# Contiguous blocks for the FP4 quantisation, weights stored by column group, squares on ScalarE, and two diagonal key tiles in one attention step

**Trace summary.** The page is one execution under the profiler, slowest core; times in us unless marked ns, Lnnn a source line. Parts: engine busy times, 40 slices in busy tenths (PEclk is TensorE's granted clock), DMA queues, the critical chain, the costliest instruction groups (busy, mean ns, idle before and its releaser), DMA issues.

```text
span 3610.3 us, 45069 instructions; the slowest of 8 cores (3555.6 to 3610.3 us)
## 1 busy us (share of the span) xinstructions
PE 2904.5 (80%) x15512; PEld 1197.3 (33%) x15512; DVE 1891.6 (52%) x2123; ACT 1473.9 (41%) x1918; POOL 588.9 (16%) x370
## 2 busy tenths in 40 slices
PE   1585778878886768798868887799996788699999
PEld 1331222222222323343433322344442322244444
DVE  4569889999995456566542535321221644321223
ACT  8583677767772111222133663520110664510110
POOL 0003335545440122222110000000000000000000
PEclk9796999889987979898989989899998998899999
DMA  3152235544543766877473000341453000341334
GB/s 107 25 98 62 57 79 117 117 106 116 117 110 120 244 97 128 153 112 163 92 127 50 1 1 1 61 77 21 70 75 67 1 1 1 53 76 30 59 76 158
DMA packets 297915, 291.10 MB, mean 81 GB/s; under 512 B 227424, under 2 KB 235872, under 8 KB 297696
## 3 DMA queue, kind: packets, MB, share of 16 engines
q1 hardware_dynamic: 254240, 167.62, 19.9%
q0 software_dynamic: 43456, 120.60, 18.8%
HBM read 277.55 MB, written 42.47 MB: 89 GB/s over the span
## 4 chain that ended last, share of the span: by engine, by line
PE 48%; DVE 14%; DMA 10%; ACT 7%; DVEq 7%; issue 4%; POOL 3%; ACTq 3%; POOLq 2%; SPq 1%
PE psA L1686 17%; PE psB L1707 8%; DMA ARENA<-wquT_s 4%; DVEq L403 3%; DMA ARENA<-QBUF 2%; PE psB L1242 2%; PE psB L1024 2%; PE psA L1653 2%; DVE QBUF L404 2%; ACTq L1460 2%; DVE QBUF L327 2%; PE psA L1040 2%; POOL QBUF L958 2%; DVEq L369 2%; PE psA L576 1%
## 5 line engine op out<-in xcount | busy, mean ns | idle before, releaser
L801 ACT ACTIVATE ARENA<-psA 128x1024 bf16<-128x1024 f32 (+3 forms) x640 | 543.0, 898 | 229.4 <-PE psA L686 132.0
L1686 PE MATMUL psA<-QBUF,ARENA 128*128 128x512 bf16 x2816 | 614.3, 381 | 19.8 <-DVE ARENA L1823 19.8
L1686 PEld LDWEIGHTS psA<-QBUF,ARENA 128*128 128x128 bf16 x2816 | 276.9, 98 | 357.3 <-issue 29.2
L1823 DVE SCALAR_TENSOR_TENSOR ARENA<-psA,B1AC,ARENA 128x512 bf16<-128x512 f32 x176 | 131.9, 750 | 495.2 <-ACT ARENA L1775 495.2
L1775 ACT ACTIVATE ARENA<-psA,B1GC 128x512 bf16<-128x512 f32 x176 | 120.7, 687 | 634.7 <-PE psA L1686 634.6
L1707 PE MATMUL psB<-ARENA 128*128 128x512 bf16 x1408 | 306.3, 379 | 0.0
L1040 PE MATMUL psA<-ARENA 128*128 128x512 bf16 (+1 forms) x768 | 192.6, 400 | 118.0 <-DMA ARENA<-wquT_s 104.9
L682 PE MATMUL psA<-ARENA 64*128 64x512 bf16 (+3 forms) x1280 | 243.9, 375 | 42.5 <-ACT ARENA L801 34.1
L703 PE MATMUL psB<-ARENA 128*64 128x512 bf16 (+3 forms) x1280 | 257.8, 399 | 23.5 <-DVE ARENA L864 23.5
L1386 POOL DMA_DIRECT2D ARENA<-w x88 | 47.1, 536 | 1302.5 <-PE psA L1686 676.0
L425 POOL TENSOR_TENSOR QBUF<-QBUF 128x1024 bf16<-128x1024 f32 (+1 forms) x84 | 199.7, 2377 | 301.2 <-DVE QBUF L390 281.1
(11 more groups left out here) (323 smaller groups left out, 4230.7 us busy)
## 6 DMA issues: line engine op xcount, KB each, us to landing
ARENA<-w POOLq DMA_DIRECT2D x88, 512.0 KB, 5.6
ARENA<-wqgT_s POOLq DMA_DIRECT2D x20, 1024.0 KB, 12.0
ARENA<-wquT_s POOLq DMA_DIRECT2D x20, 1024.0 KB, 16.6
ARENA<-x_in SPq DMA_DIRECT2D x32, 512.0 KB, 6.7
x_s<-ARENA SPq DMA_DIRECT2D x32, 512.0 KB, 3.8
ARENA<-x_s SPq DMA_DIRECT2D x32, 512.0 KB, 5.2
QBUF<-wg SPq DMA_DIRECT2D x22, 512.0 KB, 4.4
QBUF<-wu SPq DMA_DIRECT2D x22, 512.0 KB, 4.2
```

Source lines behind the costliest of these rows:

```text
L801: e.activation(k.U0[:, i % 4, :, off:512], k.psA[:, b:b + 2, off:512], AF.Exp).then_inc(s.ex, 1)
L1686: mm = t.matmul(k.psA[:, 2 * (st % 2) + ag, :], k.W1S[:, n % 4, ag, ic, :], k.XH[:, ic, c:c + 512], start=(ic == 0), stop=(ic == 7))
```

**Starting point.**

- median of 3 runs: 3600.52 us (3599.06 to 3607.51)
- the profiled execution: 3611.81 us, its span 3610.3 us
- busy, share of the span: TensorE 80%, VectorE 52%, ScalarE 41%, GpSimd 16%
- last chain by engine: TensorE 48%, VectorE 14%, DMA 10%, ScalarE 7%, VectorE's queue 7%
- span of the 8 cores: 3555.6 to 3610.3 us, granted clock 0.909 to 0.918

**Task.**

```python
# layer 0; x is (8, 2048, 1024), one of the 8 per core
xn = layernorm(x)
x = x + attn0(xn) + ffn0(xn)
# attn0: 16 heads of 64 = two halves of 32 with rotary positions, 4 key/value heads, causal:
#   y = (softmax(q1 k1) - sigmoid(lambda) * softmax(q2 k2)) @ v ; y / rms(y) ; y @ Wout.T
# ffn0:
def fp4_quant_dequant(t):                 # blocks of 16 along the last axis
    scale = max(max(abs(block)) / 6, 1e-12)
    return nearest_in(0, .5, 1, 1.5, 2, 3, 4, 6; block / scale) * scale
def fp4_linear(t, w): return fp4_quant_dequant(t) @ fp4_quant_dequant(w).T
h = silu(fp4_linear(xn, w_gate)) * fp4_linear(xn, w_up)      # w_gate, w_up (2816, 1024)
ffn0 = fp4_linear(h, w_down)                                 # w_down (1024, 2816)
# layer 1 (untouched): layernorm, a linear attention, and two layers of local attention + GEGLU
```

**Patch.** Five things change together. (1) A block's 16 values are adjacent, and the host no longer reorders the weights. (2) The square of a quantisation tile is made by ScalarE, between two exponentials, in place of GpSimd. (3) The quantised gate and up weights are stored by groups of 512 columns, so that a partition's load is one contiguous run of 8 KB in place of 8 runs of 1 KB. (4) The second diagonal key tile (384 queries) and the fourth (128 queries) share one step of 512 (576 steps in all), with one mask matmul for both; QPACE and the places of the small steps follow. (5) The first group's gate and up weights are loaded one barrier earlier, beside the output projection, and the down weights are loaded in six pieces.

```diff
...
 QB0 = 1.5625 * 2.0 ** 41
 
 
-def blocks(ap, W):
-    return ap.rearrange("p (g m b) -> p g m b", g=W // 256, m=16)
+def blocks(ap):
+    return ap.rearrange("p (b m) -> p b m", m=16)
 
 
 def per_block(ap, W):
-    g = W // 256
-    return ap.rearrange("p (g b) -> p g b", g=g).unsqueeze(2).broadcast_to((128, g, 16, 16))
-
-
-def dve_block_max(k, dst, src, W):
-    k.ve.tensor_reduce(dst.rearrange("p (g b) -> p g b", b=16),
-                       src.rearrange("p (g m b) -> p g b m", m=16, b=16),
-                       axis=AX.X, op=ALU.max, apply_absolute_value=True)
+    return ap.unsqueeze(2).broadcast_to((128, W // 16, 16))
+
+
+def dve_block_max(k, dst, src):
+    k.ve.tensor_reduce(dst, blocks(src), axis=AX.X, op=ALU.max, apply_absolute_value=True)
 
 
 def q_tiles(k):
...
                                  (h["wu0"], h["wquT_s"], 22, ((0, 1024),)),
                                  (h["wd0"], h["wdqT_s"], 8, ((0, 1024), (1024, 1024), (2048, 768)))):
         src = src.rearrange("(r p) w -> p r w", p=128)
-        dst = dst.rearrange("(bb p) o -> p bb o", p=128)
         for r in range(nrt):
             for c0, W in parts:
-                out.append((None, src[:, r, c0:c0 + W],
-                            dst[:, c0 // 128:(c0 + W) // 128, 128 * r:128 * r + 128], W))
+                if nrt == 22:
+                    to = dst[r // 4][:, :, 128 * (r % 4):128 * (r % 4) + 128]
+                else:
+                    to = dst.rearrange("(bb p) o -> p bb o", p=128)[:, c0 // 128:(c0 + W) // 128, 128 * r:128 * r + 128]
+                out.append((None, src[:, r, c0:c0 + W], to, W))
     return out
 
 
...
     y = k.QY[:, n % 2, 0:W]
     d = k.QLD[:, n % 2, 0:W] if j is None else y
     v.drain()
-    v.tensor_tensor(blocks(y, W), blocks(d, W), per_block(k.QR[:, n % 2, 0:W // 16], W), op=ALU.mult).then_inc(q.y, 1)
+    v.tensor_tensor(blocks(y), blocks(d), per_block(k.QR[:, n % 2, 0:W // 16], W), op=ALU.mult).then_inc(q.y, 1)
 
 
 def dve_qt(k, q, n):
...
         dve_qq(k, q, n - 1)
 
 
-def pool_qs(k, q, n):
-    g = k.ge
-    j, src, dst, W = k.qt[n]
-    y = k.QY[:, n % 2, 0:W]
-    g.wait_ge(q.y, n + 1)
-    g.drain()
-    g.tensor_tensor(k.QS2[:, n % 2, 0:W], y, y, op=ALU.mult).then_inc(q.sq, 1)
+def act_qs(k, q, n):
+    W = k.qt[n][3]
+    k.se.wait_ge(q.y, n + 1)
+    if n >= 2:
+        k.se.wait_ge(q.out, n - 1)
+    k.se.activation(k.QS2[:, n % 2, 0:W], k.QY[:, n % 2, 0:W], AF.Square).then_inc(q.sq, 1)
 
 
 def pool_qf(k, q, n):
...
     g.wait_ge(q.b, n + 1)
     if n >= 2:
         g.wait_ge(q.tr[n % 2], 16 * (n // 2))
-    g.tensor_tensor(blocks(k.QO[:, n % 2, 0:W], W), blocks(k.QS2[:, n % 2, 0:W], W),
+    g.tensor_tensor(blocks(k.QO[:, n % 2, 0:W]), blocks(k.QS2[:, n % 2, 0:W]),
                     per_block(k.QTS[:, n % 3, 0:W // 16], W), op=ALU.mult).then_inc(q.out, 1)
 
 
 def pool_q(k, q):
     for n in range(NQ):
-        pool_qs(k, q, n)
-        if n:
-            pool_qf(k, q, n - 1)
-    pool_qf(k, q, NQ - 1)
+        pool_qf(k, q, n)
 
 
 def sp_qload(k, q, n):
...
     out = []
     for c in range(4):
         for h in range(16):
-            for kt in range(4 * c + 4):
-                out.append((c, h, kt, max(0, 128 * (kt - 4 * c))))
+            for n in range(4 * c + 1):
+                out.append((c, h, n, [(n, 0, 0, 512)], 0))
+            out.append((c, h, 4 * c + 1, [(4 * c + 1, 128, 128, 384), (4 * c + 3, 0, 384, 128)], 0))
+            out.append((c, h, 4 * c + 2, [(4 * c + 2, 256, 256, 256)], 256))
     return out
 
 
 def unit_end(c, h):
-    return 16 * 2 * c * (c + 1) + (h + 1) * (4 * c + 4)
+    return 16 * (2 * c * c + c) + (h + 1) * (4 * c + 3)
 
 
 def pe_s0(k, s, i, st):
     t = k.te
-    c, h, kt, off = st
-    cols = slice(512 * c + off, 512 * c + 512)
-    diag = kt >= 4 * c
+    c, h, n, segs, off = st
+    bank = 2 * (i % 2)
     if i >= 2:
         t.wait_ge(s.ex, i - 1)
-    for j in range(2):
-        mm = t.matmul(k.psA[:, 2 * (i % 2) + j, off:512], k.KP[64 * j:64 * j + 64, h // 4, 128 * kt:128 * kt + 128],
-                      k.QP[64 * j:64 * j + 64, h, cols], start=True, stop=not diag, tile_position=(64 * j, 0))
-    if diag:
+    for kt, u0, q0, w in segs:
+        cols = slice(512 * c + q0, 512 * c + q0 + w)
         for j in range(2):
-            mm = t.matmul(k.psA[:, 2 * (i % 2) + j, off:off + 128], k.idb[:], k.NEGM[:], start=False, stop=True)
+            mm = t.matmul(k.psA[:, bank + j, u0:u0 + w], k.KP[64 * j:64 * j + 64, h // 4, 128 * kt:128 * kt + 128],
+                          k.QP[64 * j:64 * j + 64, h, cols], start=(kt == segs[0][0]), stop=(n < 4 * c),
+                          tile_position=(64 * j, 0))
+    if n >= 4 * c:
+        nm = len(segs)
+        for j in range(2):
+            mm = t.matmul(k.psA[:, bank + j, off:off + 128 * nm], k.idb[:],
+                          k.NEGM[:].unsqueeze(1).broadcast_to((128, nm, 128)), start=False, stop=True)
     mm.then_inc(s.sc, 1)
 
 
 def pe_pv0(k, s, i, st):
     t = k.te
-    c, h, kt, off = st
+    c, h, n, segs, off = st
     m = 16 * c + h
-    last = kt == 4 * c + 3
+    last = n == 4 * c + 2
     t.wait_ge(s.ex, i + 1)
-    if kt == 0:
+    if n == 0:
         if m >= 2:
             t.wait_ge(s.oe, m - 1)
         if h == 0 and c:
             t.wait_ge(s.le, c)
     kv = 64 * (h // 4)
-    for j in range(2):
-        t.matmul(k.psB[64 * j:64 * j + 64, m % 2, off:512], k.V0[:, kt, kv:kv + 64], k.U0[:, i % 4, j, off:512],
-                 start=(kt == 0), stop=last, tile_position=(0, 64 * j))
-    for j in range(2):
-        mm = t.matmul(k.psB[64 * j:64 * j + 64, 2, off:512], k.ONESL[:, 63 - h:127 - h], k.U0[:, i % 4, j, off:512],
-                      start=(h == 0 and kt == 0), stop=(h == 15 and last), tile_position=(0, 64 * j))
+    for kt, u0, q0, w in segs:
+        for j in range(2):
+            t.matmul(k.psB[64 * j:64 * j + 64, m % 2, q0:q0 + w], k.V0[:, kt, kv:kv + 64],
+                     k.U0[:, i % 4, j, u0:u0 + w], start=(n == 0), stop=last, tile_position=(0, 64 * j))
+    for kt, u0, q0, w in segs:
+        for j in range(2):
+            mm = t.matmul(k.psB[64 * j:64 * j + 64, 2, q0:q0 + w], k.ONESL[:, 63 - h:127 - h],
+                          k.U0[:, i % 4, j, u0:u0 + w],
+                          start=(h == 0 and n == 0), stop=(h == 15 and last), tile_position=(0, 64 * j))
     mm.then_inc(s.pv, 1)
+
+
+def bc_steps(c, h):
+    return (2 * c + 3, 4 * c + 2) if h == 0 else (2, 2 * c + 3)
 
 
 def pe_bc0(k, s, c, h):
...
 
 def act_attn(k, s):
     e = k.se
-    for i, (c, h, kt, off) in enumerate(steps0()):
+    for i, (c, h, kt, segs, off) in enumerate(steps0()):
         e.wait_ge(s.sc, i + 1)
         if i >= 4:
             e.wait_ge(s.pv, i - 3)
         b = 2 * (i % 2)
         e.activation(k.U0[:, i % 4, :, off:512], k.psA[:, b:b + 2, off:512], AF.Exp).then_inc(s.ex, 1)
+        if k.qs < NQ and pace(max(i - 4, 0)) >= 4 * k.qs + 3:
+            act_qs(k, k.q, k.qs)
+            k.qs += 1
         if c and h % 2 and kt == 2 * c + 2:
             act_sqy0(k, s, c - 1, h // 2)
-        if c and h % 2 and kt == 2 * c + 5:
+        if c and h % 2 and kt == min(2 * c + 5, 4 * c + 2):
             act_rms0(k, s, c - 1, h // 2, 3)
+    while k.qs < NQ:
+        act_qs(k, k.q, k.qs)
+        k.qs += 1
     for p in range(9):
         if p < 8:
             if p >= 2:
...
                               op1=ALU.mult).then_inc(s.ew, 1)
 
 
-QPACE = ((0, 0), (64, 35), (192, 89), (384, 197), (640, 340))
-
-
-def dve_fill(k, u):
+QPACE = ((0, 0), (48, 35), (160, 89), (336, 197), (576, 340))
+
+
+def pace(u):
     for (u0, m0), (u1, m1) in zip(QPACE, QPACE[1:]):
         if u0 <= u <= u1:
             goal = int(m0 + (m1 - m0) * (u - u0) / (u1 - u0))
+    return goal
+
+
+def dve_fill(k, u):
+    goal = pace(u)
     while k.qm < goal:
         dve_q(k, k.q, k.qm)
         k.qm += 1
...
 def dve_attn(k, s):
     v = k.ve
     for c in range(4):
-        L = 4 * c + 4
+        L = 4 * c + 3
         for h in range(16):
             m = 16 * c + h
             u = unit_end(c, h) - L
             if c and h % 2 == 0:
+                if h == 0:
+                    dve_fill(k, u + 2 * c + 2)
                 dve_z0(k, s, c - 1, h, k.psB[:, 3, :])
-                dve_fill(k, u + L // 2)
+                dve_fill(k, u + bc_steps(c, h)[1] - 1)
                 dve_z0(k, s, c - 1, h + 1, k.psB[:, 3, :])
             if c and h % 2:
                 dve_yc0(k, s, c - 1, h // 2, k.psB[:, 3, :])
-                dve_fill(k, u + L // 2 + 2)
+                dve_fill(k, u + (L + 1) // 2 + 2)
                 dve_ys0(k, s, c - 1, h // 2)
             dve_fill(k, u + L)
             v.wait_ge(s.pv, unit_end(c, h))
...
 
 def pool_ffn_load(k, s, g):
     oc, w = g % 6, OCS[g % 6]
-    for dst, src in ((k.WGS, "wqgT_s"), (k.WUS, "wquT_s")):
-        k.ge.dma_start(out=dst[:, g % 2, :, 0:w],
```

(55 more changed lines are left out.)

**After the run.** Faster: a run takes 4.8% less time than it did.

The changed kernel took 3430.18 us (median of 4 runs, 3426.53 to 3496.89) beside 3601.07 us for the kernel before (4 runs, 3599.06 to 3607.51). The ratio is 0.9519, 95% interval 0.9503 to 0.9536: about 173 us faster, where 101 were forecast.

The account below looks back on a forecast made before the run. VectorE was taken to pace the first attention, and TensorE to wait for up weights in the feed-forward stage. 50 + 45 + 8, about 103 us off 3600.5, gave 3500 us, between 3430 and 3570.

Parts of the forecast that it names:

- 50 us for the squares: First attention: squares moved to ScalarE save VectorE some 85 us, of which about 50 us comes back as time.
- 45 for the weight loads: Feed-forward stage: contiguous 8 KB rows cut the landing some 4 us for each of 23 groups; half taken, 45 us.
- 8 for the first load: Feed-forward start: the first load moves ahead of the output projection's end and saves its 8 us.
- the block maximum, put at nothing: Quantisation on VectorE: contiguous blocks may shorten the block maximum too; nothing counted for that.
- VectorE paces the attention: First attention: VectorE sets the pace, busy 48.36 of 50 us beside TensorE's 42.48 and ScalarE's 37.81.
- its rounding steps are stretched by GpSimd's squares: First attention: without the overlap, VectorE's last tile step loses about 0.8 us and the one ahead 0.2, 84 times.
- only part of VectorE's saving would come back: First attention: with ScalarE and TensorE filling up, about 50 of VectorE's 85 us comes back.
- ScalarE would hold 85 to 90%: First attention: ScalarE gains 87 us of squares, less some 10, and holds 85 to 90% of some 800 us.
- 10 us of ScalarE's time: First attention: 64 exponentials merged away take some 10 us off ScalarE's work.
- The way to slower: Feed-forward: GpSimd's multiply doubles, 24 groups lose 4 us each; squares cancel the attention's gain; near 3690 us. Slower: chance 0.07.

**Why the direction was right and the gain was put too small.**

The kernel went from 3601.1 to 3430.2 us (ratio 0.9519, 0.9503 to 0.9536), some 173 us; 101 were forecast, with 3430 as the lowest time allowed for. **The main cause is VectorE's relief in the first attention**, where it was the busiest engine (763.5 of 848 us, in some windows 48 of 50): it had some 1.7 us less to do for each of 84 quantised tiles, and was busy 148.9 us less in all. With both of its sources undone (squares on GpSimd, a block's values 16 apart) and everything else as changed, the kernel took 3529 us and the attention ended 92.9 us later; the whole change had moved that end by 105.9 us.

The forecast had three terms, and singly each came out close: 50 us for the squares (53.0 measured in the attention), 45 for the weight loads (46.4 in the feed-forward stage) and 8 for the first load (10.1). What it lacked was the block maximum, put at nothing: 35.7 us in the attention and 10.0 in the feed-forward stage. Of the 185.4 us between the two profiles some 30 are left: 4 by which the two sources of VectorE's relief are worth more together than singly, 13 in the attention, and 13 in the medians of the feed-forward stage, which hang on two cores of the profile before. The first two terms were close by luck in part, as is said below.

- **That VectorE paces the attention and that its rounding steps are stretched by GpSimd's squares: right.** I took 0.8 us from one step and 0.2 us from the other, 85 us in all. With the squares alone put back on GpSimd they took 2001 and 1467 ns instead of 1226 and 1218, 1.02 us a tile, and the kernel took 3481.7 us, 51 more. These two steps were rightly sized, but the sum was too small: VectorE was busy 106.3 us longer, as a tile's small scale step (530 instead of 319 ns, in this run alone) and the scaling of the attention's output (1136 instead of 730 ns) slowed too. The Trainium skill, page "SBUF — State Buffer", section "Who interferes with whom", says that a VectorE instruction with two SBUF inputs contends with a GpSimd instruction that reads SBUF and that `tensor_reduce` never does; the trace agrees: both rounding steps have two such inputs, and the block maximum stayed at 1219 and 1214 ns.
- **That the contiguous blocks were worth nothing countable: this step failed.** The prediction said that adjacent blocks may shorten the block maximum and counted nothing for it, without a reason. The maximum went from 1888 to 1219 ns, 0.67 us for 84 tiles, 56 us of the very engine that was the limit. With this alone undone the attention ended 35.7 us later, the feed-forward stage took 10.0 us more, and the kernel took some 3469 us. The row stood in the same view as the others; it took 1888 ns where VectorE's elementwise multiply of the same width took 1225, and that difference was the hint. The Trainium skill, page "SBUF — State Buffer", section "Door 1: The DMA port swizzle", says that a step to a new 16-byte line of SBUF costs extra; a step of 16 values of 4 bytes is 64 bytes, and the trace agrees, 1219 against 1888 ns.
- **That only part of VectorE's saving would come back, as ScalarE and TensorE fill up: right, but the share was too high for this term.** 50 of 85 us were allowed, 0.59. Undoing the squares moved the attention's end by 53.0 us for 106.3 us of VectorE's busy time (0.50), undoing the blocks 35.7 for 53.7 (0.66), both 92.9 for 151.5 (0.61). That 50 us came so near the 53.0 is luck: too little work times too high a share. That ScalarE would hold 85 to 90% came true, with 637.4 of 742 us (86%); TensorE held 610.3 (82%).
- **The attention's own steps were counted only as 10 us of ScalarE's time.** With the four diagonal tiles in a step each again, ScalarE was busy 11.2 us more, so that term was right, but the attention ended 23.4 us later. With the first small step of a block of queries (it spreads the reciprocals of the softmax sums) back at its old place, it ended 14.6 us later: TensorE then waited three times, 34.4 us in all, for VectorE's chain of reciprocals, and some 15 us less for VectorE elsewhere. These waits were in the trace of before (37.3 us in three waits), and I did not look at them. But while VectorE is the limit both together, with the pacing, are worth only 105.9 - 92.9 = 13 us, by subtraction.
- **The feed-forward stage was given 45 us and gained 69.4; the loads themselves are worth what was forecast, with both factors off.** I let the landing of the up weights fall by 4 us for each of 23 groups and took half; it fell by 7.1, from 16.6 to 9.5 us (163 us over 23 groups), and TensorE's wait for them from 104.9 to 39.7 us. With runs of 1 KB put back alone the stage took 46.4 us more, 0.28 of those 163, the wait was 90.2 us, and the kernel took 3476.3 us. Of the 39.7 us still waited, 29.2 stand ahead of the four groups of 256 columns, whose loads are still made of short runs and landed no sooner (15.3 us, 15.2 before). Another 10.0 us are the contiguous blocks (a maximum of 2286 instead of 3600 ns and GpSimd's multiply of 3667 instead of 4090 on the chain of every group). By the medians over the cores 13 us are then left. Core by core hardly anything is: the even cores gained 67.5 us on the mean, of which the runs of 1 KB took back 55.5 and the blocks 8.5, and cores 5 and 7 gained 41.6, of which these took back 36.1 and 8.1. In the profile of before cores 1 and 3 took some 25 us longer than 5 and 7, and that makes the remainder. The loading of the down weights in six pieces was not run alone.
- **The earlier first load, 8 us: in line with what was seen, but not shown.** From the last exponential to the first feed-forward matmul it is 10.1 us less, and it stays so (112.2 us instead of 113.7) with the 1 KB runs put back; the early load was not undone alone.
- **The way to slower did not come about.** With the scale broadcast along the innermost axis and adjacent blocks GpSimd's multiply went from 4088 to 3667 ns, faster and not twice as slow, and the squares between the exponentials left ScalarE waiting for VectorE only 3.1 us in all (core 2).

The prices overlap. The pair that relieves VectorE cost 3529 - 3430 = 99 us when undone together (uncertain by some 10 us, as the kernel before took 3611 us at best beside that run and 3599 beside the changed kernel); with 46 for the runs, 22 for the merged step and 9 for the later small step that is 176 us without the early load, more than the 173 measured, since the last two parts count little until VectorE is relieved.

**What to carry to other kernels.**

When an engine is the limit, write down every one of its instructions that the change touches, each with its time and with the time that the same width takes elsewhere in the trace; a term that is set to zero for caution is still a forecast. Here half to two thirds of the relief came back, with the next engines, TensorE and ScalarE, busy 78% and 69% of the attention before; do not count on all of it, and read the waits at the boundaries of a stage too. When the price of an overlap is taken from two instructions, look for the others that run beside the same engine. A load that a matmul waits for should be one long run per partition, if what writes it can be changed to store it so.

**What the runs showed of the hardware.**

- VectorE's maximum over blocks of 16 values of 4 bytes took 1219 ns for 1024 adjacent values and 1888 ns with the 16 values of a block 64 bytes apart (2286 and 3600 ns for 2048). GpSimd's multiply of 2048 values of 2 bytes took 3667 ns with adjacent blocks and the scale broadcast innermost, and 4088 ns the other way.
- The second of two loads of 1 MB landed 9.5 us after issue in runs of 8 KB and 17.4 us in runs of 1 KB, beside the same transposes and stores. With 1 KB the four even cores needed 592.3 to 596.6 us for the feed-forward stage and the four odd ones 562.3 to 568.6; with 8 KB it was 534.2 to 543.8 and 530.5 to 534.0. Why the cores of a pair differ was not looked into.
- With GpSimd's squares beside them, VectorE's two rounding steps of 1024 values took 2001 and 1467 ns instead of 1226 and 1218, its scaling of 512 values of the attention's output 1136 instead of 730, and its block maximum 1214 instead of 1219 ns.
- The relief of VectorE came back at 0.50 for the squares, 0.66 for the blocks and 0.61 for both together, where I had expected slack to swallow the first part and the last to count in full. Why the squares' share is the lowest stays open; with them back on GpSimd ScalarE also had 67.5 us less to do.
